# A graph network in one kernel: in the projections, VectorE normalises rows one block further ahead

## What was changed

Where there is a weight, VectorE normalises block 0 ahead of the loop, and in step j it normalises block j+1, and then does the score work of block j-1, as before. The wait inside normalise stays: block j+1 is written once the transposes of block j-1, which read the same buffer, are done. The projection without a weight keeps its order. The buffers and the orders of the other engines are the same.

```diff
             post = attend if att is not None else keep if score is not None else None
 
+            if w is not None:
+                normalise(0, 0, 0)
+
             def body(j, r, g):
 
-                normalise(j, r, g)
+                if w is None:
+                    normalise(j, r, g)
+                elif not isinstance(j, int) or j + 1 < NB:
+                    normalise(j + 1, 1 - r, g + r)
                 if post is None:
                     return
                 if isinstance(j, int):
```

## The program it belongs to

```python
def _layernorm(x, axis=-1, eps=1e-05):
    m = jnp.mean(x, axis=axis, keepdims=True)
    v = jnp.var(x, axis=axis, keepdims=True)
    return (x - m) / jnp.sqrt(v + eps)

def _gat_layer(h, W, al, ar, b, src, dst, n_nodes, n_heads, d, residual):
    feat = (h @ W).reshape(n_nodes, n_heads, d)
    el = jnp.einsum('nhd,hd->nh', feat, al)
    er = jnp.einsum('nhd,hd->nh', feat, ar)
    ...
# ffn of layer 0:   h = (x_flat @ W_gat).reshape(M, HEADS, NUM_EXPERTS), with att_src, att_dst for al, ar
# gnn of layer 1:   the normalised rows alone
# ffn of layer 1:   gate_scores = x @ Wg + bg
x = x + _L0_gnn_ref(_layernorm(x, axis=-1), ...)
x = x + _L0_ffn_ref(_layernorm(x, axis=-1)[None], ...)[0]
x = x + _L1_gnn_ref(_layernorm(x, axis=-1), ...)
x = x + _L1_ffn_ref(_layernorm(x, axis=-1)[None], ...)[0]
```

## Where the time went without the edit

| what | value |
|---|---|
| time, median of 3 | 11781.88 us (11776.23 to 11784.46) |
| the profiled execution | 11780.55 us, its span 11778.8 us |
| granted TensorE clock over the span | 0.794 of full speed |
| busy in the span | TensorE 75%, VectorE 65%, GpSimd 43%, ScalarE 34% |

### One profiled run, no edit

How to read it: one execution, slowest core, us unless ns; L and a number is a source line. 1 busy time by engine, 2 the same in 40 slices (tenths; PEclk the granted TensorE clock), 3 DMA queues, 4 the chain that set the end, 5 groups by cost and what they waited for, 6 DMA issues and landing times. The chain is left out here.

```text
span 11778.8 us, 185090 instructions
## 1 busy us (share of the span) xinstructions
PE 8844.3 (75%) x51832; PEld 6455.5 (55%) x52376; DVE 7624.1 (65%) x18962; ACT 3977.4 (34%) x12347; POOL 5028.8 (43%) x4906
## 2 busy tenths in 40 slices
PE   4353189379998379998278998879957886389999
PEld 2222169267776257777257777656633334256666
DVE  7879599279998478998578888752245554522222
ACT  1506212156666156666133333322200001022221
POOL 0707426067775067776056666530017772000000
PEclk8575565589999589999578888779976657599999
DMA  0000000034346134336011112850013332010000
GB/s 27 2 6 2 8 1 3 23 94 101 100 100 82 43 90 100 100 100 88 24 14 12 12 12 12 11 23 0 0 47 105 105 105 45 0 33 0 0 0 22
DMA packets 277369, 486.03 MB, mean 41 GB/s; under 512 B 107706, under 2 KB 181279, under 8 KB 276384
## 3 DMA queue, kind: packets, MB, share of 16 engines
q0 software_dynamic: 199840, 405.52, 19.9%
q1 hardware_dynamic: 76672, 70.49, 1.8%
HBM read 438.40 MB, written 37.53 MB: 40 GB/s over the span
## 5 line engine op out<-in xcount | busy, mean ns | idle before, releaser
L1004 POOL DMA_INDIRECT g_g<-table_gat,g_node x1976 | 2016.5, 1021 | 812.7 <-issue 521.0
L1297 PE MATMUL g_p_o<-g_msg,g_ohf 128*128 128x260 f32 (+1 forms) x6520 | 1373.1, 351 | 218.3 <-issue 217.4
L1004 POOL DMA_INDIRECT g_g<-table_ffn,g_node x1284 | 1235.7, 962 | 649.4 <-DVE g_msg L1105 337.2
L1261 PE MATMUL g_p_mx<-g_elt,headsel 128*128 128x128 bf16 x13040 | 1397.7, 235 | 93.8 <-issue 48.3
L1261 PEld LDWEIGHTS g_p_mx<-g_elt,headsel 128*128 128x128 bf16 x13040 | 1026.0, 106 | 562.7 <-issue 227.1
L1663 POOL DMA_INDIRECT g_g<-table_gin,g_node x844 | 804.3, 953 | 1207.5 <-DVE g_lane L660 950.6
L1297 PEld LDWEIGHTS g_p_o<-g_msg,g_ohf 128*128 128x128 f32 x6520 | 1072.0, 200 | 336.9 <-issue 247.8
L1545 DVE TENSOR_TENSOR e_t<-e_pd,e_b2s 128x256 f32<-128x256 f32 x588 | 249.6, 424 | 1469.2 <-PE e_pd L1602 1469.2
L1039 DVE TENSOR_REDUCE g_tf<-g_p_mx 128x4 f32<-128x2048 f32 x494 | 1126.4, 2280 | 34.0 <-PE g_p_mx L1263 22.0
L1263 PE MATMUL g_p_mx<-negbig,g_noh 128*128 128x512 bf16 x2716 | 1133.1, 417 | 6.1 <-issue 6.1
L1589 PE MATMUL e_pu<-e_yt,e_w1s 128*128 128x448 f32 x2688 | 1051.1, 551 | 6.6 <-ACT e_yt L1558 6.6
(11 more groups left out here) (473 smaller groups left out, 14507.9 us busy)
## 6 DMA issues: line engine op xcount, KB each, us to landing
g_g<-table_gat,g_node POOLq DMA_INDIRECT x1976
g_g<-table_ffn,g_node POOLq DMA_INDIRECT x1284, 2.7
g_g<-table_gin,g_node POOLq DMA_INDIRECT x844, 2.7
table_gat<-p_tb SPq DMA_DIRECT2D x98, 135.0 KB, 1.9
hidden_rows<-h SPq DMA_DIRECT2D x7, 896.0 KB, 4.0
h_again<-hidden_rows SPq DMA_DIRECT2D x7, 896.0 KB, 10.9
table_gin<-p_y SPq DMA_DIRECT2D x49, 128.0 KB, 1.7
X<-in_x SPq DMA_DIRECT2D x1, 6144.0 KB
```

Source lines behind the costliest of these rows:

```text
L1004: eng.indirect_dma_start(out=gath[i % NG][:, t, :], out_offset=None, in_=table, in_offset=bass.IndirectOffsetOnAxis(ap=node[:, i, t:t + 1] ...
L1261: eng.matmul(p_mx[:, t, h, :], pg.headsel[:, h, :], elt[r % 2][:, t, :], start=(h == 0), stop=False, skip_group_check=True)
L1297: x = eng.matmul(p_o[r % 2][:, 0:HEADS * W], ohf[r % 4][:, t, :], msg[r % 2][:, t, :, :], start=(t == 0), stop=(t == T - 1))
```

## Forecast, written ahead of the run

A circle of about 4.9 us spanning two blocks, TensorE's 2.50 us, and in the narrow projections VectorE's or TensorE's own work were to bound it; savings of 114, 102, 69 and 42 us sum to 327: 11455 us, range 11400 to 11540.

## On the chip

Run time went down by 3.4%.

The changed kernel takes 11386.2 us (11374.73 to 11389.04), the kernel before 11783.17 us beside it: ratio 0.9660, 95% interval 0.9643 to 0.9677. That is 397 us less, where 327 were forecast; the time lies 14 us under the stated range.

The account below looks back on a forecast made before the run.

Parts of the forecast that it names:

- the direction: Whole kernel: the change makes it faster, chance 0.95; within 0.2% 0.03, slower 0.02.
- what bounded it, and that the turn-taking ends: Four weighted projections: the circle from products through VectorE to transposes stays about 4.9 us but spans two blocks, about 2.5 each.
- the term for the two wide projections: First and second projections: 2.75 and 2.7 us a block, TensorE itself needing 2.50; 114 and 102 us saved.
- side case: First two projections: denser work lifts TensorE's clock from 0.50, they fall towards VectorE's 2.1 us, 50 us more come off.
- the margins of the narrow projections: Third: VectorE's 2.0 us, 2.3 with waits on stores, 69 us saved; last: TensorE's busy 1.35 us, sized 1.45, 42 saved.
- the way to a slower kernel: Normalisation of 0.41 us ahead of each block's score work, if on the path, adds 80 us: 11862 us; slower, chance 0.02.

## Review

### Why the forecast had the direction and the overlap right and the clock and the size wrong

**The main cause.** In the four projections with a weight (two wide ones with products 272 columns wide, two narrow ones with 32 and 8; 49 blocks each), VectorE normalised a block only behind the score work of an earlier one, which waited for that earlier block's products, so TensorE and VectorE took turns: TensorE worked 2.50 us and idled 2.40 us or more, 5.08 us a block in the first projection. With the normalisation one block earlier, the same circle of normalisation, transposes, products, copy and score work carries two blocks at a time, and a block costs half of it: 2.13 us. The four projections save 137, 132, 82 and 50 us by the traces, 402 in all, against a measured 397 (11783.17 to 11386.2 us). With the lead in the two wide projections alone the kernel was 270 us faster than before, which is their share. About 50 of the 397 us, by an estimate worked out below, are due to TensorE's clock and not to the overlap itself.

**Right: what bounded it, and that the turn-taking ends.** The forecast said that nothing is removed, that the circle stays and spans two blocks. Two experiments show that it does. The products done twice made them 0.91 us longer and two blocks 0.91 us longer, 4.27 to 5.18. A second copy on ScalarE made the copy 0.29 us later and two blocks 0.29 us longer, 4.27 to 4.56. Each addition costs half of itself per block.

**Wrong: the term for the two wide projections.** They were sized at 2.75 and 2.7 us a block, with TensorE's 2.50 us as it was at the low clock, 114 and 102 us saved. They took about 2.1 us a block, and 137 and 132 us were saved, 54 us more than forecast. The granted clock did not stay at 0.50 (1.2 GHz): on the denser work it rose to 1.00 (2.4 GHz) within the first 10 us of the first projection, and TensorE's part of a block fell from 2.50 to 1.45 us. How much that is worth was measured from both sides. Without the lead, five unused wide products per block lifted the clock and took 97 us off the kernel before, 97 / 98 = 0.99 us for each of the 98 blocks of the two. With the lead, doing the products twice, so that TensorE's part took 2.36 us at the high clock, cost 45 us; for the full 2.50 us it would be 1.05 / 2 x 98 = 51 us, an estimate from the same rows. The lead halves what the clock is worth, since TensorE's part counts once in two blocks. At the low clock the circle would take 4.27 + 1.05 = 5.32 us for two blocks by this estimate, 2.66 us a block, so the forecast had the circle itself within 0.1 us. It named the rise and 50 us for it, but as a side case that widened the range (its own figures, from 2.75 and 2.7 down to 2.1 us, give 61), and took the low clock for the likeliest. With it the sum is 327 + 50 = 377 us, 11405 us, still inside the range; it took the next miss as well to leave it.

That activity releases the clock is what the Trainium skill states (TensorE: Matmul & The Clock Gate, "What's actually happening"). By that rule, the trace agrees for the wide projections: 0.50 before with TensorE busy 88.86 of 180 us, 1.00 after with 12.69 of 20. For the narrow ones TensorE's busy share doesn't bear it out: there it was busy 41.23 of 60 us and 19.62 of 20, and the clock stayed at 0.50.

**Wrong by less: the margins of the narrow projections.** The third was sized at 2.3 us a block, VectorE's 2.0 plus 0.3 for waits on stores. It took 95.9 / 48 = 2.00; the trace shows one wait on a store there, 1.4 us on ScalarE, and 82 us were saved instead of 69. The limit was not quite the one forecast either: VectorE still waited 0.19 us for ScalarE's copy in every second block, so the circle set the pace, and VectorE's own work is 1.90 us a block, as measured where TensorE's part was made shorter by the high clock. The last was sized at 1.45 us, TensorE's busy 1.35 and a margin. It took 60.8 / 48 = 1.27, less than the busy time per block before, because back to back the records of transposes and products overlap (transposes started at 9860.89 us while the products before them ran to 9861.04); 50 us were saved instead of 42. The two narrow projections together saved 21 us more than forecast.

**Not met: the way to a slower kernel.** The forecast's strongest case was 0.41 us of normalisation ahead of each block's score work, with the path running through that work and the store, 80 us for 196 blocks. (In the second projection the row operation takes 0.294 us, so its own sum would be 75.) In the changed kernel VectorE still waits 0.46 us for ScalarE's copy ahead of the score work of every second block in the first projection, so the normalisation placed there holds that work up in the other half of the blocks at most, and the circle gains far more than that.

### What to carry to other kernels

When two engines take turns through a circle of waits, as here, one more block of lead on one of them halves the cost per block until an engine's own work is the limit. The sum that fitted every projection here is the larger of the circle divided by the blocks in it (4.27 / 2 = 2.13 us in the first) and each engine's own serial time (VectorE's 1.90 us, TensorE's 1.45 there; TensorE's was the larger in the last projection). When a stretch shows a granted clock of 0.50 and the change makes TensorE's wide products denser, the sum is to be done at both clocks: here the wide projections rose to 1.00 and the narrow ones stayed at 0.50. What the clock gives back counts only as often as TensorE's part stands in the circle per block, here once in two.

### What the hardware showed that was not expected

The busy share of TensorE doesn't tell its clock. In the projection with products 8 columns wide it was busy 19.62 of 20 us at a granted 0.50, while in the first projection, with products 272 columns wide, it stayed at 1.00 with TensorE busy 12.69 of 20. Two unused products 256 columns wide per block, in the two narrow projections, lifted them to 1.00 as well, and the third projection got 4 us shorter (95.9 to 92.0) with more work on TensorE. Between these runs the mix differs: transposes and narrow products alone, or wide products with them. Whether it was the transposes or the narrow products that went with the low clock wasn't taken apart here. The Trainium skill (TensorE: Matmul & The Clock Gate, "Part 4: PE-mode transpose") says that a transpose doesn't count as busy in the same way; the last projection, where transposes take 0.69 us beside products of 0.86 and TensorE is always busy at the low clock, agrees with that but doesn't show it apart from the width.

Two ScalarE copies of 128x264 with no wait between them started 0.29 us apart though each lasted 0.39.
